# A graph-attention kernel: the batch loop written out, and the next batch's x loaded ahead of the spreading

## The edit

All batches are written out on all engines, so that every wait has a constant count; the increment behind a wait is gone; and SyncE issues the four loads of the next batch's x before the spreading of q's second half.

```diff
-    def wait_for(eng, semaphore, count, apart=False):
-        if isinstance(count, int) and count <= 0:
-            return
-        eng.wait_ge(semaphore, count)
-        if apart:
-            eng.sem_inc(wait_passed, 1)
+    def wait_for(eng, semaphore, count):
+        if count > 0:
+            eng.wait_ge(semaphore, count)
...
-            def batch(b, first=False, last=False):
-                spread(b, "q", 1)
+            def batch(b, first, last):
                 if not last:
                     for q in range(QUARTERS):
                         load_x(b + 1, q)
+                spread(b, "q", 1)
                 if not first:
                     store_y(b - 1, 1, 0)
                 spread(b, "k", (1, 0))
...
-            batch(0, first=True)
-            with sp.Fori(1, B - 1) as b:
-                batch(b)
-            batch(B - 1, last=True)
+            for b in range(B):
+                batch(b, b == 0, b == B - 1)
```

More of the change, by code:

```diff
@@ L158, in graph_attention @@
         attn_ready = sem("attn_ready")
-        wait_passed = sem("wait_passed")
         def unit(u):
@@ L169, in is_first @@
         def is_first(b, what, arg):
-            return isinstance(b, int) and b == 0 and (what, arg) in FIRST_SPLIT
+            return b == 0 and (what, arg) in FIRST_SPLIT
         def split_for(b, what, arg):
@@ L187, in normalise_x @@
         def normalise_x(eng, b, q):
-            wait_for(eng, rstd_ready, nth(b, "h", q), apart=True)
+            wait_for(eng, rstd_ready, nth(b, "h", q))
             for t in range(2):
@@ L212, in spread @@
             def spread(b, what, arg):
-                wait_for(sp, split_ready, nth(b, what, arg), apart=True)
+                wait_for(sp, split_ready, nth(b, what, arg))
                 back = CU * (arg - 1) if what == "q" else HALVES * CU * (arg[0] - 1)
-                wait_for(sp, scores_ready, U * b + back, apart=True)
+                wait_for(sp, scores_ready, U * b + back)
                 for j in range(HG):
@@ L221, in load_x @@
             def load_x(b, q):
-                wait_for(sp, product["h"], nth(b - 1, "h", q), apart=True)
+                wait_for(sp, product["h"], nth(b - 1, "h", q))
                 sp.dma_start(xh[:, q, :, :], quarter_view(x, b, q)).then_inc(x_loaded[q], DMA)
@@ L227, in load_res @@
                 for p in range(2):
-                    wait_for(sp, y_stored[p], DMA * (2 * b + half), apart=True)
+                    wait_for(sp, y_stored[p], DMA * (2 * b + half))
                     sp.dma_start(res[:, p, :, :], quarter_view(x, b, 2 * half + p)).then_inc(res_loaded[p], DMA)
             def store_y(b, half, p):
-                wait_for(sp, y_ready, nth(b, "o", (half, p)), apart=True)
+                wait_for(sp, y_ready, nth(b, "o", (half, p)))
                 sp.dma_start(quarter_view(out, b, 2 * half + p), res[:, p, :, :]).then_inc(y_stored[p], DMA)
@@ L325, in prep_product @@
                     half, pair = arg
-                    if isinstance(b, int) and b == 0:
+                    if b == 0:
                         pe.wait_ge(wo_loaded, DMA)
@@ L336, in prep_product, with prep_bank_free @@
                 mm.then_inc(product["qk" if what in "qk" else what], 1)
-            def prep_bank_free(b, what, arg, apart=False):
+            def prep_bank_free(b, what, arg):
                 free = {"h": h_ready, "q": split_ready, "k": split_ready, "v": v_ready, "o": y_ready}[what]
-                wait_for(pe, free, nth(b, what, arg), apart)
+                wait_for(pe, free, nth(b, what, arg))
             def score(b, u):
@@ L349, in score @@
                         wait_for(pe, spread_done[i], spreads(b, OPERANDS_FOR_CHUNK[u // CU], i))
-                if isinstance(b, int) and b == 0 and u < HG:
+                if b == 0 and u < HG:
                     pe.wait_ge(first_spread[j], 2 * len(FIRST_SPLIT) * DMA)
@@ L365, in transposes @@
                 if j in EARLY:
-                    wait_for(pe, exp_ready, len(EARLY) * (GROUPS * b + u // HG) + EARLY.index(j) + 1, apart=True)
+                    wait_for(pe, exp_ready, len(EARLY) * (GROUPS * b + u // HG) + EARLY.index(j) + 1)
                 else:
-                    wait_for(pe, shifted_ready, len(LATE) * (GROUPS * b + u // HG) + LATE.index(j) + 1, apart=True)
+                    wait_for(pe, shifted_ready, len(LATE) * (GROUPS * b + u // HG) + LATE.index(j) + 1)
                 banks = work[WORK_OF[j]]
@@ L428, in batch @@
                     u = HG * n
-                    wait_for(pe, block_taken, U * b + u, apart=True)
+                    wait_for(pe, block_taken, U * b + u)
                     if n > 0 or not first:
                         for what, arg, off in prep_of(n - 1, first, last) if n > 0 else prep_of(GROUPS - 1, False, False):
-                            prep_bank_free(b + off - (n == 0), what, arg, apart=True)
+                            prep_bank_free(b + off - (n == 0), what, arg)
                     transposes(b, u)
                     score_ahead(u + AHEAD)
-                    wait_for(pe, attn_ready, GROUPS * b + n - 1, apart=True)
+                    wait_for(pe, attn_ready, GROUPS * b + n - 1)
                     transposes(b, u + 1)
                     score_ahead(u + AHEAD + 1)
-                    wait_for(pe, block_taken, U * b + u + 1, apart=True)
+                    wait_for(pe, block_taken, U * b + u + 1)
                     transposes(b, u + 2)
                     score_ahead(u + AHEAD + 2)
-                    wait_for(pe, block_taken, U * b + u + 2, apart=True)
+                    wait_for(pe, block_taken, U * b + u + 2)
                     transposes(b, u + 3)
@@ L475, in norm_step @@
                 elif step == 2:
-                    wait_for(dve, bn_done, nth(b, "h", q), apart=True)
+                    wait_for(dve, bn_done, nth(b, "h", q))
                     for t in range(2):
@@ L516, in mask_and_min @@
                 dve.wait_ge(mask_ready, half * QT + qt + 1)
-                if isinstance(b, int) and b == 0 and u == RING - len(FIRST_SPLIT):
+                if b == 0 and u == RING - len(FIRST_SPLIT):
                     for done in first_spread:
@@ L522, in mask_and_min @@
                 wait_for(dve, block_ready, 2 * (U * b + u + 1 - RING))
-                wait_for(dve, scores_ready, U * b + u + 1, apart=True)
+                wait_for(dve, scores_ready, U * b + u + 1)
                 slot = u % RING
@@ L669, in shift @@
             def shift(b, u):
-                wait_for(pool, masked_ready, U * b + u + 1, apart=True)
+                wait_for(pool, masked_ready, U * b + u + 1)
                 slot = u % RING
```

## The computation

```python
h = relu(layernorm(x))                       # x: (8, 1024, 256)
q, k, v = (split_heads(h @ W + b) for W, b in ((Wq, bq), (Wk, bk), (Wv, bv)))   # 8 heads of 32
scores = einsum('bqhd,bkhd->bhqk', q, k) / sqrt(32) + (1 - adj) * -1e9
out = einsum('bhqk,bkhd->bqhd', softmax(scores), v).reshape(8, 1024, 256) @ Wo + bo
return x + out
```

## Baseline

| | before |
|---|---|
| time, median of 3 runs | 1229.72 us (1225.02 to 1231.27) |
| the profiled execution's own time | 1223.83 us |
| its span | 1222.0 us |
| mean granted TensorE clock | 0.973 |
| PE busy | 1137.4 us (93%) |
| POOL, DVE, ACT busy | 1009.1, 885.9, 867.0 us |
| instructions of all engines | 52408 |

### Profiler output for the unedited kernel

How to read it: one execution, slowest core, us unless ns; L and a number is a source line. 1 busy time by engine, 2 the same in 40 slices (tenths; PEclk the granted TensorE clock), 3 DMA queues, 4 the chain that set the end, 5 groups by cost and what they waited for, 6 DMA issues and landing times.

```text
span 1222.0 us, 52408 instructions
## 1 busy us (share of the span) xinstructions
PE 1137.4 (93%) x20608; PEld 878.8 (72%) x20608; DVE 885.9 (72%) x1610; ACT 867.0 (71%) x1121; POOL 1009.1 (83%) x1160
## 2 busy tenths in 40 slices
PE   5699998999889998899988999889998899999997
PEld 3477786777767777677766777667786677777876
DVE  4587776877668776687767877678776686777774
ACT  2587876777668786677866787667876678778784
POOL 2599887899678996699876998769987699888897
PEclk9799998999999999999998999999999999999999
DMA  7540503414125141342314323143221333224111
GB/s 223 164 104 22 126 27 104 125 45 105 39 80 131 38 105 38 94 117 55 88 38 111 100 70 73 39 113 97 72 71 54 105 90 76 66 80 106 38 29 54
DMA packets 70375, 101.17 MB, mean 83 GB/s; under 512 B 10496, under 2 KB 36352, under 8 KB 70144
## 3 DMA queue, kind: packets, MB, share of 16 engines
q1 hardware_dynamic: 70144, 97.82, 30.6%
HBM read 22.28 MB, written 8.39 MB: 25 GB/s over the span
## 4 chain that ended last, share of the span: by engine, by line
PE 85%; SPq 4%; issue 4%; DMA 3%; DVE 2%; ACT 1%; DVEq 0%; POOL 0%; ACTq 0%
PE work L373 23%; PE scores L358 22%; PE work L396 16%; PE work L314 10%; PE work L322 5%; PE work L334 4%; SPq L210 4%; PE work L388 3%; DMA xh<-in_x_dram 2%; PE work L307 1%; ACT probs_t L628 1%; DVE split L492 0%; ACT split L609 0%; DMA bk_sb<-in_L_gnn_bk_dram 0%; DVE res L509 0%
## 5 line engine op out<-in xcount | busy, mean ns | idle before, releaser
L525 DVE CUSTOM_DVE_ANT_0 ring<-scores,mask 128x1024 f32<-128x1024 f32 x512 | 604.6, 1220 | 158.3 <-PE scores L358 150.4
L373 PEld LDWEIGHTS work<-ident,ring 64*128 64x128 f32 x8192 | 337.8, 143 | 156.6 <-issue 130.0
L626 ACT COPY probs_t<-work 128x1024 f32<-128x1024 f32 x256 | 259.9, 1015 | 256.5 <-PE work L373 254.2
L373 PE MATMUL work<-ident,ring 64*128 64x64 f32 x8192 | 364.8, 229 | 54.3 <-DVE res L509 28.3
L673 POOL TENSOR_SCALAR ring<-ring,rowmin 128x1024 f32<-128x1024 f32 x256 | 287.4, 1123 | 148.4 <-DVE rowmin L525 136.9
L358 PE MATMUL scores<-k,q 64*128 64x512 f32 x2048 | 386.0, 450 | 14.0 <-DMA k<-ring 8.6
L681 POOL TENSOR_TENSOR pair_sum<-probs_t 128x512 f32<-128x512 f32 x256 | 328.4, 1283 | 0.0
L616 ACT ACTIVATE ring<-ring,rowmin 128x1024 f32<-128x1024 f32 x256 | 291.5, 1140 | 14.3 <-DVE rowmin L525 14.3
L628 ACT ACTIVATE probs_t<-work 128x1024 f32<-128x1024 f32 x256 | 262.7, 1026 | 25.0 <-PE work L373 24.1
L396 PE MATMUL work<-probs_t,v 128*32 128x128 f32 x8192 | 247.4, 273 | 0.0
L396 PEld LDWEIGHTS work<-probs_t,v 128*32 128x32 f32 x8192 | 226.5, 110 | 0.0
(11 more groups left out here) (41 smaller groups left out, 665.5 us busy)
## 6 DMA issues: line engine op xcount, KB each, us to landing
q<-split SPq DMA_DIRECT2D x248, 128.0 KB, 2.7
k<-split SPq DMA_DIRECT2D x240, 128.0 KB, 2.8
xh<-in_x_dram SPq DMA_DIRECT2D x32, 256.0 KB, 3.8
res<-in_x_dram SPq DMA_DIRECT2D x32, 256.0 KB, 2.8
out_dram<-res SPq DMA_DIRECT2D x32, 256.0 KB, 2.1
mask<-in_adj_dram SPq DMA_DIRECT2D x8, 512.0 KB, 7.3
k<-ring SPq DMA_DIRECT2D x16, 128.0 KB, 2.7
q<-ring SPq DMA_DIRECT2D x8, 128.0 KB, 2.7
```

The source lines that it names most:

```text
L373: mm = pe.transpose(banks[:, r, t * QP:(t + 1) * QP], ring[rows, u % RING, t * P:(t + 1) * P], ident[rows, rows])
L525: dve.tensor_tensor_reduce(ring[:, slot, :], scores[u % 2][:, :], mask[:, half * QT + qt, :], 1.0, 3.4e38, ALU.add, ALU.min, rowmin[:, slo ...
L626: act.copy(dst, work[WORK_OF[j]][:, :, :]).then_inc(block_taken, 1)
```

## Timing with the edit

The kernel now needs 6.3% less time.

The changed kernel takes 1151.10 us (median, 1149.43 to 1152.63) against 1230.49 us for the kernel before, measured beside it: a ratio of 0.9365 (95% interval 0.9337 to 0.9393), 79.4 us faster. The profiled execution took 1152.24 us; its span is 1150.2 us, 71.8 us less than before, at a mean granted clock of 0.991.

The account below looks back on a forecast made before the run. The prediction took TensorE, busy for 93% of the span, to bound the kernel. From 1229.7 us it took 26 us for back edges and 33 us for the late x, then added 2 us for small waits: 1173 us, range 1155 to 1190 us.

Parts of the forecast that it names:

- The late x costs 4.7 us in each of seven batches, 33 us: TensorE's wait on VectorE's res addition, as x loads behind q's spreads, vanishes whole: 7 x 4.7, 33 us saved.
- A back edge costs 5.3 us, five of them 26 us: At the batch loop's back edge, TensorE loses about 5.3 us; writing out removes five: about 26 us saved.
- The dropped increments bring nothing: Semaphore increments dropped between pieces of work, where TensorE is hardly idle, were given no gain.
- Small waits surface, 2 us: Small waits that surface once the large ones are gone add 2 us to the time.
- Sum: Whole kernel: 1229.7 - 26 - 33 = 1171 us, plus 2 us for small waits, 1173 us.
- The strongest way to a slower kernel: Issue stalls at seven batch starts, 5.3 us each, with x still late: about 1240 us; chance of over 0.5% slower 0.03.

## Review

### Why the prediction had the mechanism right and the size too small

The main cause of the 79.4 us is that two standstills of TensorE in each batch are gone: the one behind the late x, worth 41.9 us of the span, and the one at the loop's back edge, worth 26.1 us. With the load of x moved and the loop kept, the kernel took 1183.9 us against 1227.2 (43.3 us less); with everything written out and only x put back behind the spreading it took 1185.7 against 1151.1 us for the changed kernel (34.6 us more, as the step with the late x took 13.5 us there and 14.7 in the kernel before). With x early, writing out all loops and dropping the increments took the rest, from 1183.9 to 1151.1 us.

- *The late x costs 4.7 us in each of seven batches, 33 us.* The place, the count and the remedy were right, the size was not. This is the step that failed most: it took the length of TensorE's wait as the cost of the standstill. In one batch, at 505.8 us, TensorE then ran on at a granted clock of 0.71 for 5.9 us, its transposes at 0.71 to 0.85 instead of 0.49 us. The step from one projection to the next was 14.7 us long instead of 8.6 (medians of six batches). Six such steps lost 36.2 us and the one of batch 0 5.7 us, together 41.9 us, 9 us more than the term. That the clock falls when TensorE stands still and comes back with work is also what the Trainium skill states (TensorE: Matmul & The Clock Gate, "What's actually happening"); the rows here agree, with 0.71 after the wait and 1.00 further on.

- *A back edge costs 5.3 us, five of them 26 us.* The trace gives 26.1 us. It came out because this term was read as a distance between two projections, so that the slow restart was in it, and not as the 4.01 us of the gap. The prediction read the gap as TensorE's own. With TensorE's loop alone written out, and x early, the kernel gained only 6.8 us, because VectorE's back edge, with an issue gap of 3.13 us, came out from behind it. The Trainium skill has a rule for such a gap: a taken branch to code outside the window of fetched instructions waits for a fetch (Runtime: NRT & Kernel Launch, "Instruction fetch mechanics"). The gap of 4.01 us at the loop's edge, and its absence in written-out code, fit that. So do the packets in the trace of the kernel before: at each of its five edges one of 16384 bytes on the instruction queue (q8 on the page) starts 0.5 to 0.9 us after TensorE stops and ends 1.6 to 2.0 us after it, and none starts in the six waits for x; elsewhere such packets mostly come every 6 to 8 us, so one alone could be chance. TensorE goes on only some 2 us after that packet's end, and what fills these 2 us no run shows. The term held only because the increments went as well, as the next point tells.

- *The dropped increments bring nothing.* This, the other step that failed, looked only at TensorE. With the increments put back on TensorE alone the changed kernel took 1155.2 us, 4 us more, which the intervals do not quite separate from nothing. But with those of VectorE alone put back it took 1164.2 us, 13.1 us more, and with all of them 1168.7 us, 17.6 more. VectorE's increment stands between its wait for scores and the mask, and TensorE's next scores wait for a mask: the hand-over went from 0.90 to 1.01 us and each group from 8.53 to 8.64 us. In the kernel before only the two written-out batches paid that, so what shows as a gain is the 3.3 us of batch 0 and some 2.4 us of batch 7 ahead of its end. In the rest of the kernel the increments' going kept a cost away: written out with its increments, the kernel was only 15.2 us faster than with the loop kept.

- *Small waits surface, 2 us.* About 0.7 us was given back in batch 7, which has no next batch to prepare: one step between its last projections took 3.1 us longer, against 2.4 us gained ahead of it. GpSimd, with 5% of the chain after and none before, sets the pace there from 1079.0 to 1138.5 us.

- *Sum.* The terms of the trace, 41.9 + 26.1 + 3.3 + 1.1 + 0.1 - 0.7 us, are the 71.8 us by which the spans differ. They were subtracted from the median of before, but they come from a profiled execution of 1223.8 us, 6.7 us under the median of 1230.5 us beside which the result was measured. The changed kernel's profiled execution lies 1.1 us above its median. These two, 7.8 us, are the 7.6 us between 71.8 and 79.4, up to 0.2 us by which the two profiled times differ less than their spans. So of the 22 us by which the forecast of 1173 us was too high, 9 are the late x, about 4 the increments and other groups, about 1 the small waits, and nearly 8 come from taking terms of a profiled execution off a median. What makes the kernel before slower in other executions no trace here shows.

The strongest way to a slower kernel, written-out code that stalls on issue at each batch's start while x still comes late, did not come about: a batch's turn takes 8.53 us.

### What to carry to other kernels

Price a standstill of TensorE by the distance between two like pieces of work across it, against the same distance elsewhere, and not by the wait row: the slow restart belongs to it. When a loop's edge shows a gap on the busiest engine, look for the same edge on every other engine before expecting it all back from one. An instruction between a wait and the work it guards is paid on whichever engine stands in the tightest hand-over, and that need not be the busiest one.

### What the runs showed of the hardware that was not expected

An increment behind a wait on VectorE lengthened the hand-over from TensorE by about 0.1 us (1.01 against 0.90 us) with constant counts, and hardly with counts in registers (0.91 us, with the increment). The back edge of a loop of 16 groups left TensorE idle for 3.7 to 4.4 us (ten edges, in the kernel before and with x early) and VectorE for 3.0 to 3.3 us (five edges, with TensorE's loop written out); the Trainium skill gives about 51 ns for a branch and 108 ns for one that compares (Advanced Engine Details and Errata, "Control Flow Timing"), which is not what a loop of this length pays here.
